# Table sets loaded by hand on ScalarE, and written-out last steps, in an xLSTM block with a ternary feed-forward layer

## The edit

A load of a table set is written ahead of each first use, one set for exponential and logarithm and one for silu; no load is put in by the compiler any more. The three passes behind the loop are replaced on each engine by a list `closing()`, with the same calls in the same order, without those that had nothing to do and without the wait at the end of each pass. The use counts of the PSUM banks have a case for it, and VectorE's `result` waits for its own counter in the last step. Cut to its core:

```diff
+CLOSING_TP = [
+    ("xq0", 7), ("xq1", 7), ("xq2", 7), ("xq3", 7)
+]
+CLOSING_AT = [
+    ("num0", 7), ("num1", 7), ("num2", 7), ("num3", 7)
+]
...
+            def use_exp():
+
+                nc.scalar.preload_act_table_set("natural_log_exp_and_others")
+
+            def use_silu():
+
+                nc.scalar.preload_act_table_set("silu_and_others")
...
# iteration, ScalarE
                 copy_qT(coming, 0)
+                use_exp()
                 exp_decay(now, 0)
                 exp_decay(now, 1)
...
                 x_norm(coming, 2, slot_coming)
+                use_silu()
                 silu(former, 2, 0)
...
                 silu(former, 3, 3)
+                use_exp()
                 exp_soft(coming)
                 log_soft(coming)
                 copy_xqT(now, 0)
                 abs_sums(now, 2)
+                use_silu()
                 silu(now, 0, 0)
...
                 norm_heads(now, 2)
+                use_exp()
                 exp_rows(coming)
                 round_h(former, 3, 1)
                 round_x(now, 1)
                 abs_sums(now, 3)
+                use_silu()
                 silu(now, 0, 2)
...
# opening, ScalarE
                 x_norm(2, 0, 2)
+                use_exp()
                 exp_soft(1)
                 log_soft(1)
                 round_x(0, 3)
                 exp_rows(1)
+                use_silu()
                 silu(0, 1, 1)
...
+            use_exp()
             act.wait_ge(dve_const, 1)
             opening()
             with act.Fori(FULL, FULL_END) as it:
                 iteration(it)
-            for it in range(FULL_END, NG + 2):
-                iteration(it)
+            closing()
...
# result, VectorE
                     dve.wait_ge(o_out[b % 2], o_out_at)
+                if step_of(g) == NG - 1:
+                    dve.wait_ge(dve_seq, count.n)
```

More of the change, by code:

```diff
@@ L65 @@
 ]
+TP_ORDER = [
+    ("q0", 1), ("q1", 1), ("q2", 1), ("q3", 1), ("gates", 1), ("xq0", 0), ("rows", 1), ("xq1", 0),
+    ("xq2", 0), ("xq3", 0)
+]
+CLOSING_TP = [
+    ("xq0", 7), ("xq1", 7), ("xq2", 7), ("xq3", 7)
+]
 OPENING_AT = [
@@ L72 @@
 ]
[L73 to L76, removed]
 AT_ORDER = [
@@ L86, in tp_use @@
         return OPENING_TP.index((what, g)) + 1
+    if isinstance(g, int) and (what, g) in CLOSING_TP:
+        return len(OPENING_TP) + (FULL_END - FULL) * len(TP_ORDER) + CLOSING_TP.index((what, g)) + 1
     i = [name for name, _ in TP_ORDER].index(what)
@@ L94, in at_use @@
         return OPENING_AT.index((what, g)) + 1
+    if isinstance(g, int) and (what, g) in CLOSING_AT:
+        return len(OPENING_AT) + (FULL_END - FULL) * len(AT_ORDER) + CLOSING_AT.index((what, g)) + 1
     i = [name for name, _ in AT_ORDER].index(what)
@@ L506, in opening, with closing @@
                 turn_h(0, 1)
+            def closing():
+                turn_h(5, 2)
+                store(5, 0)
+                load_v(7, 0)
+                store(5, 1)
+                load_v(7, 1)
+                load_v(7, 2)
+                spread_rows(7, 0)
+                turn_h(5, 3)
+                spread_rows(7, 1)
+                store(5, 2)
+                store(5, 3)
+                load_v(7, 3)
+                turn_h(6, 0)
+                spread_rows(7, 2)
+                spread_rows(7, 3)
+                turn_h(6, 1)
+                turn_h(6, 2)
+                store(6, 0)
+                store(6, 1)
+                turn_h(6, 3)
+                store(6, 2)
+                store(6, 3)
+                turn_h(7, 0)
+                turn_h(7, 1)
+                turn_h(7, 2)
+                store(7, 0)
+                store(7, 1)
+                turn_h(7, 3)
+                store(7, 2)
+                store(7, 3)
             opening()
@@ L854, in opening, with closing @@
                 transpose_xq(1, 3)
+            def closing():
+                gate_up(6, 1, 3)
+                gate_up(6, 2, 0)
+                gate_up(6, 2, 1)
+                numerators(7, 0)
+                down(6, 0)
+                gate_up(6, 2, 2)
+                gate_up(6, 2, 3)
+                gate_up(6, 3, 0)
+                gate_up(6, 3, 1)
+                numerators(7, 1)
+                down(6, 1)
+                gate_up(6, 3, 2)
+                gate_up(6, 3, 3)
+                transpose_xq(7, 0)
+                numerators(7, 2)
+                gate_up(7, 0, 0)
+                gate_up(7, 0, 1)
+                down(6, 2)
+                numerators(7, 3)
+                gate_up(7, 0, 2)
+                transpose_xq(7, 1)
+                gate_up(7, 0, 3)
+                gate_up(7, 1, 0)
+                gate_up(7, 1, 1)
+                down(6, 3)
+                transpose_xq(7, 2)
+                gate_up(7, 1, 2)
+                transpose_xq(7, 3)
+                gate_up(7, 1, 3)
+                gate_up(7, 2, 0)
+                gate_up(7, 2, 1)
+                down(7, 0)
+                gate_up(7, 2, 2)
+                gate_up(7, 2, 3)
+                gate_up(7, 3, 0)
+                gate_up(7, 3, 1)
+                down(7, 1)
+                gate_up(7, 3, 2)
+                gate_up(7, 3, 3)
+                down(7, 2)
+                down(7, 3)
             pe.wait_ge(pool_const, 1)
@@ L1253, in opening, with closing @@
                 copy_xqT(1, 3)
+            def closing():
+                silu(6, 1, 3)
+                use_exp()
+                exp_decay(7, 0)
+                exp_decay(7, 1)
+                use_silu()
+                silu(6, 2, 0)
+                silu(6, 2, 1)
+                round_h(6, 1, 0)
+                round_h(6, 1, 1)
+                abs_sums(7, 0)
+                use_exp()
+                exp_decay(7, 2)
+                use_silu()
+                silu(6, 2, 2)
+                norm_heads(7, 0)
+                silu(6, 2, 3)
+                use_exp()
+                exp_decay(7, 3)
+                use_silu()
+                silu(6, 3, 0)
+                round_h(6, 2, 0)
+                silu(6, 3, 1)
+                abs_sums(7, 1)
+                round_h(6, 2, 1)
+                x1_less_mean(7, 0, 1)
+                round_x(7, 0)
+                silu(6, 3, 2)
+                norm_heads(7, 1)
+                silu(6, 3, 3)
+                copy_xqT(7, 0)
+                abs_sums(7, 2)
+                silu(7, 0, 0)
+                round_h(6, 3, 0)
+                silu(7, 0, 1)
+                x1_less_mean(7, 1, 1)
+                norm_heads(7, 2)
+                round_h(6, 3, 1)
+                round_x(7, 1)
+                abs_sums(7, 3)
+                silu(7, 0, 2)
+                silu(7, 0, 3)
+                copy_xqT(7, 1)
+                norm_heads(7, 3)
+                x1_less_mean(7, 2, 1)
+                silu(7, 1, 0)
+                silu(7, 1, 1)
+                round_h(7, 0, 0)
+                round_x(7, 2)
+                x1_less_mean(7, 3, 1)
+                round_h(7, 0, 1)
+                copy_xqT(7, 2)
+                round_x(7, 3)
+                silu(7, 1, 2)
+                copy_xqT(7, 3)
+                silu(7, 1, 3)
+                silu(7, 2, 0)
+                silu(7, 2, 1)
+                round_h(7, 1, 0)
+                round_h(7, 1, 1)
+                silu(7, 2, 2)
+                silu(7, 2, 3)
+                silu(7, 3, 0)
+                round_h(7, 2, 0)
+                silu(7, 3, 1)
+                round_h(7, 2, 1)
+                silu(7, 3, 2)
+                silu(7, 3, 3)
+                round_h(7, 3, 0)
+                round_h(7, 3, 1)
             act.dma_start(CT[:, 0, 0:3 * KC * 8], gate_w).then_inc(gate_w_in, 16)
@@ L1750, in opening, with closing @@
                     count.n = 0
+            def closing():
+                multiply(5, 3, 0)
+                sum_gates(7)
+                x1_stats(6, 0, 0)
+                multiply(5, 3, 1)
+                forget_rows(7)
+                head_stats(6, 1)
+                x1_scale(6, 0)
+                h_max(5, 3)
+                result(5, 1, 2)
+                convert_h(5, 2)
+                multiply(5, 3, 2)
+                state_update(6, 1)
+                multiply(5, 3, 3)
+                h_scale(5, 3)
+                head_stats(6, 2)
+                x1_stats(6, 1, 0)
+                multiply(6, 0, 0)
+                cumulate_rows(7)
+                multiply(6, 0, 1)
+                h_max(6, 0)
+                state_update(6, 2)
+                x1_scale(6, 1)
+                x1_stats(6, 2, 0)
+                copy_cols(7)
+                head_stats(6, 3)
+                convert_h(5, 3)
+                keep_floor(7)
+                multiply(6, 0, 2)
+                multiply(6, 0, 3)
+                result(5, 2, 2)
+                h_scale(6, 0)
+                x1_scale(6, 2)
+                keep_decay(7, 0)
+                x1_stats(6, 3, 0)
+                decay_argument(7, 0)
+                multiply(6, 1, 0)
+                x1_scale(6, 3)
```

(114 more changed lines are left out.)

## The computation

```python
log_fg = jax.nn.log_sigmoid(fg)
cums = concatenate([zeros, cumsum(log_fg)])
log_D = where(mask, cums[:, None] - cums[None, :], -inf)[1:, 1:] + ig[None, :]
D = exp(log_D - max(log_D))
C = (qh @ kh.T) / sqrt(DH) * D
h = (C / (maximum(abs(C.sum(-1)), exp(-max(log_D))) + 1e-6)) @ vh
x = x + layernorm_per_head(h) * outnorm_weight
# feed-forward: act_quant rounds to 8 bits by row, weight_quant to -1, 0, 1
gate = silu(act_quant(layernorm(x)) @ weight_quant(w_gate).T)
up = act_quant(layernorm(x)) @ weight_quant(w_up).T
x = x + act_quant(gate * up) @ weight_quant(w_down).T
```

## Where the time went without the edit

| | before |
|---|---|
| time, median of 3 | 639.19 us (636.15 to 640.9) |
| span of the profiled execution | 635.9 us |
| TensorE busy | 556.9 us (88%) |
| VectorE busy | 491.1 us (77%) |
| ScalarE busy | 484.1 us (76%) |
| GpSimd busy | 321.0 us (50%) |
| ScalarE table loads | 79, of 1,283 ns each |

### Profiler output for the unedited kernel

How to read it: one execution, slowest core, us unless ns; L and a number is a source line. 1 busy time by engine, 2 the same in 40 slices (tenths; PEclk the granted TensorE clock), 3 DMA queues, 4 the chain that set the end, 5 groups by cost and what they waited for, 6 DMA issues and landing times. The chain is left out here.

```text
span 635.9 us, 12210 instructions
## 1 busy us (share of the span) xinstructions
PE 556.9 (88%) x3280; PEld 355.7 (56%) x3332; DVE 491.1 (77%) x1366; ACT 484.1 (76%) x755; POOL 321.0 (50%) x515
## 2 busy tenths in 40 slices
PE   7885687969899989998989998999899999989995
PEld 7785555546546645565546645665556554455432
DVE  2156876876897788968898788968898789988872
ACT  3786788585979788895889687887889697786731
POOL 4067772534663666464573566374655566245200
PEclk9979897998999999999999999999999999999998
DMA  8869302620755246520854266522663044423324
GB/s 329 368 229 330 122 2 83 183 51 1 200 144 140 49 114 189 178 51 5 224 135 116 49 165 165 148 49 41 200 158 98 15 110 123 133 39 88 74 47 118
DMA packets 100768, 80.53 MB, mean 127 GB/s; under 512 B 69248, under 2 KB 85760, under 8 KB 98176
## 3 DMA queue, kind: packets, MB, share of 16 engines
q1 hardware_dynamic: 100160, 79.71, 43.7%
q10 hardware_dynamic: 576, 0.44, 0.3%
HBM read 54.84 MB, written 8.52 MB: 100 GB/s over the span
## 5 line engine op out<-in xcount | busy, mean ns | idle before, releaser
L675 PE MATMUL GU<-WQ,xqT 128*128 128x512 bf16 x988 | 234.0, 382 | 16.0 <-DVE FF L1481 10.5
L675 PEld LDWEIGHTS GU<-WQ,xqT 128*128 128x128 bf16 x1024 | 97.9, 98 | 128.1 <-DVE FF L1481 17.5
L690 PE MATMUL ACC<-WQ,FF 128*128 128x512 bf16 x496 | 115.7, 382 | 6.2 <-DMA FF<-FF 5.3
L1481 DVE TENSOR_TENSOR FF<-FF,GU 128x512 f32<-128x512 f32 x128 | 86.4, 681 | 16.4 <-ACT FF L1006 10.4
L1006 ACT ACTIVATE FF<-GU,cgu 128x512 f32<-128x512 f32 x128 | 86.4, 685 | 16.0 <-PE GU L675 15.6
L690 PEld LDWEIGHTS ACC<-WQ,FF 128*128 128x128 bf16 x512 | 50.0, 98 | 63.1 <-DMA FF<-FF 7.2
L1014 ACT ACTIVATE FF<-FF,hs 128x1024 int16<-128x1024 f32 x64 | 72.4, 1148 | 10.7 <-DVE hs L1512 8.3
L974 ACT ACTIVATE work<-AT,pb 128x128 f32<-128x128 f32 x128 | 48.1, 457 | 22.3 <-POOL pb L1853 22.3
L622 PE MATMUL AT<-vext,CT 128*128 128x129 f32 x256 | 50.3, 287 | 10.3 <-DVEq L1430 6.1
L1815 POOL TENSOR_TENSOR qw<-qT,bc 128x512 f32<-128x512 f32 x28 | 36.0, 1286 | 45.3 <-DMA bc<-gate_rows 44.9
L984 ACT ACTIVATE work<-work,magic,xs 128x512 f32<-128x512 f32 x32 | 26.0, 812 | 34.3 <-DVE xs L1467 34.2
(11 more groups left out here) (122 smaller groups left out, 1094.9 us busy)
## 6 DMA issues: line engine op xcount, KB each, us to landing
bc<-gate_rows SPq DMA_DIRECT2D x32, 512.0 KB, 4.6
xin<-in_x SPq DMA_DIRECT2D x32, 256.0 KB, 5.2
kT<-in_ctx_t SPq DMA_DIRECT2D x8, 1024.0 KB, 6.9
vext<-in_ctx SPq DMA_DIRECT2D x32, 256.0 KB, 5.4
out<-FF SPq DMA_DIRECT2D x32, 256.0 KB, 4.4
WQ<-in_w_gate SPq DMA_DIRECT2D x4, 1024.0 KB, 12.9
FF<-in_w_up SPq DMA_DIRECT2D x4, 1024.0 KB, 20.7
WQ<-in_w_down SPq DMA_DIRECT2D x2, 1024.0 KB, 11.3
```

The lines of the kernel that those rows point to most:

```text
L675: last = nc.tensor.matmul(dst, xqT[:, b, P * k:P * (k + 1)], w[:, k, 512 * j:512 * (j + 1)], start=(k == 0), stop=(k == KC - 1))
L690: last = nc.tensor.matmul(ACC[:, :], hT[:, b % 2, P * k:P * (k + 1)], WD[:, 4 * place(2, k // 4) + k % 4, :], start=(k == 0), stop=(k == J ...
L1481: V.tensor_tensor(h[:, b % 2, 512 * j:512 * (j + 1)], sg[:, j % 2, :], GU[:, 2 * (j % 2) + 1, :], ALU.mult).then_inc(h_done, 1)
```

## Expected

TensorE, 88% busy, bounds the loop; the opening is a chain of short steps through ScalarE, VectorE, GpSimd and TensorE. Terms of 2.3, 1.8, 1.5 and 0.3 us sum to 5.9 us: 633.5 us predicted, between 628.5 and 638.

## Measured

Change in run time: -0.92%.

The changed kernel takes 634.55 us, the median of 11 runs (630.59 to 636.6), against 640.16 us for the kernel before (11 runs, 636.15 to 641.9). The ratio is 0.9908 with a 95% interval from 0.988 to 0.9936: 0.9% faster, 5.9 us by the ratio and 5.6 us by the two medians. The runs of both kernels lie in two groups about 4 us apart (before 636.15 to 637.99 and 639.19 to 641.9 us, after 630.59 to 632.78 and 634.55 to 636.6 us), and the means of like groups differ by 5.6 and 5.3 us. The profiled execution has a span of 630.0 us instead of 635.9 us.

What follows compares the result with a forecast made beforehand.

Steps and rivals of the forecast that it cites:

- The count: Whole kernel: 79 table loads become 70, taking 9 x 1.283 = 11.5 us off ScalarE, only part of it on the path.
- The start: Opening: first load moved ahead of GpSimd wait, two loads of step 0 gone; up to 3.8 us, 2.3 given.
- Step 1: Opening: two loads (2.6 us) lost ahead of silus feeding products for which TensorE waited 0.63 and 1.36 us; 1.8 us.
- The loop: Five passes: one lost load each, ahead of the copy for which TensorE waited 0.32 us; 5 x 0.3 = 1.5 us.
- The written-out last steps: Behind the loop: lists drop drains ending three passes, add four already met VectorE waits; about 0.3 us.
- The way to the other side: Opening paced by weights' chain, earlier silus shift into VectorE's queue order without freeing TensorE; only noise left, 640 us.

## Looking back

### Why the prediction was right in its total and wrong in its parts

The main cause: the change saves nine table loads of 1,283 ns and moves the first one ahead of a wait. This shortens the start by about 3 us (the first copy of the quantised activations starts at 66.36 us instead of 69.28 us) and each pass of the loop by 0.5 to 0.6 us (four passes take 278.56 us instead of 280.69 us); the measured gain is 5.9 us of 640.16 (ratio 0.9908, 0.988 to 0.9936). With the written-out last steps but the compiler's loads the ratio was 0.9983 (0.9952 to 1.0014). The forecast of 633.5 us (639.19 less the sum of 5.9 is 633.3) lay 1 us from the measured 634.55 us and within its range. That its total of 5.9 us was met is luck: one of its steps failed outright, two were sized too small, and these errors nearly cancelled (1.5 us too much in step 1, against 0.6 us too little at the start and 1.2 to 1.4 us in the loop).

- *The count, nine loads and 11.5 us of ScalarE.* Right: the trace has 70 loads instead of 79. That only a part of it would reach the end was right too.
- *The start, three loads in the chain, 2.3 us of at most 3.8.* The mechanism was right, the term was small: the first copy of the quantised activations came 2.9 us earlier. In four traces with the start's loads as changed it started at 65.50 to 66.36 us (mean 65.9), in four with all three as before at 68.91 to 71.53 us (mean 69.8), so 3 to 4 us. The delay is a whole one up to the sums of the second weight: they began at 35.43 us before and at 31.77 us after, 3.66 us earlier, of which 0.7 us had been given back by that copy. With all five loads of the opening as before and the rest of the change kept, the two places were again at 35.45 and 68.91 us, and the ratio was 0.9957 (0.9932 to 0.9981) instead of 0.9877 (0.9831 to 0.9922) of the changed kernel beside it. With the start's three loads alone as before the ratio was 0.9937 (0.9911 to 0.9963).
- *Step 1, two loads ahead of silus, 1.8 us.* This step failed. It took TensorE's 0.63 and 1.36 us of waiting for VectorE's product of the gate as the price of ScalarE's loads. In the trace the 0.63 us became 1.75 us when the loads went, mainly because TensorE's products ahead of it took 2.22 us instead of 3.19 us, at a higher granted clock; the 1.36 us stayed. With only these two loads put back the kernel took 633.57 us, a ratio of 0.991 (0.9881 to 0.994), as without them. The releaser's name was read one step deep: VectorE's product had no wait of its own, it stood in VectorE's queue behind the steps of the gates, these stood behind an update of the state, and that update waited for TensorE. The gain there was 0.28 us. In a second execution of the changed kernel the eight products for that update ran at the higher clock, in 1.06 us instead of 1.93 us, and VectorE's step behind the logarithm came 2.94 us after the start of the gates' sums, against 3.93 us in the first execution and 4.22 us before the change; but there the eight products behind the wait took 3.41 us instead of 1.90 us, with a granted clock of 0.50 from 106 to 108 us, and the products that follow started no sooner, 44.5 us after the first copy of the quantised activations against 44.0 us in the first execution.
- *The loop, 5 x 0.3 = 1.5 us.* The wait, TensorE's for the copy behind the load, was the right one; its size was not. The prediction took the 0.32 us of idle time beside the product's row. From the last product of the numerators to the first of the next batch TensorE's starts lie 0.71 us apart with the load (374.11 to 374.82 us) and 0.22 us without (369.88 to 370.10 us), so 0.49 us went. Four passes took 280.69 to 280.98 us in three traces with the load and 278.39 to 278.78 us in seven without: 2.3 us, 0.58 us a pass, 2.9 us in all five. With one load a pass put back by hand, and nothing else, they took 280.98 us. Where the 0.09 us between 0.49 and 0.58 us stand was not followed.
- *The written-out last steps, 0.3 us.* The stretch behind the loop, from the last result of step 5 on, is 0.3 us shorter in the two profiles (93.34 and 93.03 us). It lies between 92.9 and 94.1 us over the runs, so this term is not shown to be more than a reading of one pair.
- *The way to the other side:* that the weights would pace the opening did not come: the weights' sums stood behind ScalarE's loads themselves and moved with them. Its other half, that earlier silus would shift in VectorE's queue order without freeing TensorE, is close to what happened in step 1.

What stays open is how much the clock adds. TensorE's granted clock fell to the lower level in the opening of each execution, at other places each time. From the first copy of the quantised activations to the queries of step 3 seven traces took 122.81 to 124.13 us, with a mean granted clock of 0.94 to 0.96 from 80 to 160 us, and three took 127.50 to 127.88 us, with 0.89. All three had the start's loads as before, but the kernel before had them too and took 124.13 us, so whether the loads bring the lower clock with them is not shown. With all of the opening's loads as before the kernel took 6.25 us more than the changed kernel beside it; in their traces 2.64 us of the delay stood at the first copy and 4.58 us came in the stretch behind it, with 0.89 against 0.96.

### What to carry to other kernels

Count table loads by the pairs of functions that follow each other, and ask first whether one set holds both: that saves the load itself, while a load that stayed gained here by hand only where it could be put ahead of a wait. Price a lost load by the gap between the starts of the waiting engine's own instructions around it, and look behind the releaser's name: if the releaser stood in its own queue behind something else, most of the load was hidden there (here 0.28 us of two loads came out). Compare waits of TensorE between two traces only where its granted clock was the same ahead of them. Where the times of one kernel spread by more than the term in question, measure a stretch of the trace between two named instructions, and read its granted clock beside it.

### What the runs showed of the hardware

In the kernel before, a switch of the table set cost ScalarE no more than its load: in one pass of the loop the logarithm's load starts at 372.61 us, right behind the exponential that ends at 372.60 us, and the logarithm starts at 373.91 us, 1.30 us later. The Trainium skill (page "ScalarE: Activation LUTs", section "What ACT_TABLE_LOAD costs") gives 1,283 ns for the load, which the trace repeats, and about 1,380 ns more for a drain; here no gap of that size stands beside this load, and the measurement decides.

The first load waited for no result of another engine once it stood ahead of the wait: it ran from 2.14 to 3.42 us, and the work behind it started at 7.25 us, when GpSimd's result came, instead of 8.54 us.

The granted clock of TensorE was 1.00, its level of 2.4 GHz, from 190 to 540 us, in the loop, in all ten traces, and fell to 0.50, its level of 1.2 GHz, for some microseconds at a time in the opening. In the changed kernel TensorE had stood 3.15 us ahead of an instruction at 60.65 us and 2.16 us ahead of one at 64.62 us, and the granted clock was 0.98 from 64 to 66 us and 0.50 from 66 to 68 us. With the same code in the opening, the stretch from the first copy of the quantised activations to the queries of step 3 took 124.13 us in the kernel before and 127.88 us with the written-out last steps alone, while four passes of the loop repeated within 0.4 us among kernels with the same loads in it.
